# Value products of two steps issued together, ahead of the second step's transposes, in two attentions

## The edit

The value products of step n-1 no longer follow the transposes and extra work of step n. At every even n from 2 on, those of n-2 and n-1 are issued together, after the scores of n+1 and before the transposes of n. The last two follow the loop. The other engines' programs are unchanged.

```diff
@@ first attention
             if n + 1 < NSTEPS:
                 a_scores(n + 1)
+            if n and n % 2 == 0:
+                if n == 2:
+                    pe.wait_ge(a.q_main, G)
+                weigh_tile(a, n - 2, TT)
+                weigh_tile(a, n - 1, TT)
             for h in range(HG):
                 turn(a, n, h, take_a("p", n, h), TT)
...
-            if n == 1:
-                pe.wait_ge(a.q_main, G)
-            if n:
-                weigh_tile(a, n - 1, TT)
         turn_recips(a, TT - 1, take_a("r", TT - 1), TT - 1)
+        weigh_tile(a, NSTEPS - 2, TT)
         weigh_tile(a, NSTEPS - 1, TT)
@@ second attention
             if n + 1 < NSTEPS:
                 b_scores(n + 1)
+            if n and n % 2 == 0:
+                if n == 2:
+                    pe.wait_ge(rope_read, G + 1)
+                for m in (n - 2, n - 1):
+                    weigh_tile(b, m, B_TILES[m // G] + 1)
             if n == NSTEPS - 1:
                 turn_recips(b, TT - 1, take_b("r", TT - 1), B_TILES[TT - 1])
...
-            if n == 1:
-                pe.wait_ge(rope_read, G + 1)
-            if n:
-                weigh_tile(b, n - 1, B_TILES[(n - 1) // G] + 1)
+        weigh_tile(b, NSTEPS - 2, B_TILES[TT - 1] + 1)
         weigh_tile(b, NSTEPS - 1, B_TILES[TT - 1] + 1)
```

## What the kernel has to compute

```python
# first attention: x is (8, 512, 512), 16 heads of 32, keys and values from ctx (8, 512, 512)
attn = softmax(einsum('bhqd,bhkd->bhqk', q, k) * SCALE)
out  = einsum('bhqk,bhkd->bhqd', attn, v)
x    = x + tanh(g_xattn) * (out.transpose(0, 2, 1, 3).reshape(B, Nq, C) @ W_proj + b_proj)

# second attention: 16 heads of 64 (32 plain + 32 rotary), causal, values are the 32 plain columns
att = einsum('bhqd,bhkd->bhqk', q, k) / sqrt(64.)
att = softmax(where(tril(ones((t, t))), att, -inf))
y   = einsum('bhqk,bhkd->bhqd', att, v)
x   = x + y.transpose(0, 2, 1, 3).reshape(b, t, H * D) @ Wo

# then a mixture of experts (top 2 of 8, and one shared expert), in float32
```

## Where the time went without the edit

| | before |
|---|---|
| timed runs, us | 394.19, 405.65, 407.54 (median 405.65) |
| profiled execution, us (its span) | 393.06 (391.3) |
| TensorE matmuls busy | 354.7 us, 91% |
| VectorE busy | 198.4 us, 51% |
| ScalarE busy | 174.4 us, 45% |
| granted TensorE clock, mean of the slowest core | 0.973 |
| value products L1287, all | 29.2 us |

### One profiled run, no edit

How to read it: one execution, slowest core, us unless ns; L and a number is a source line. 1 busy time by engine, 2 the same in 40 slices (tenths; PEclk the granted TensorE clock), 3 DMA queues, 4 the chain that set the end, 5 groups by cost and what they waited for, 6 DMA issues and landing times.

```text
span 391.3 us, 7557 instructions; the slowest of 8 cores (385.3 to 391.3 us)
## 1 busy us (share of the span) xinstructions
PE 354.7 (91%) x2986; PEld 247.4 (63%) x2986; DVE 198.4 (51%) x469; ACT 174.4 (45%) x440; POOL 148.6 (38%) x123
## 2 busy tenths in 40 slices
PE   2789999999999999999999888999869999999980
PEld 2668776766677799766767666799634444444430
DVE  0572088889798634257775755544923335111110
ACT  2523499858676402456775656231111223322220
POOL 3157380165462214517962511104411343452331
PEclk9999999999999999999999999986989999999996
DMA  7892032000000000032961001950296545546523
GB/s 170 280 299 87 0 111 109 2 2 2 2 3 3 2 26 4 2 107 95 294 259 50 30 2 43 314 210 0 87 243 209 90 78 102 90 79 102 80 30 50
DMA packets 8545, 36.62 MB, mean 94 GB/s; under 512 B 1264, under 2 KB 1280, under 8 KB 6464
## 3 DMA queue, kind: packets, MB, share of 16 engines
q1 hardware_dynamic: 4320, 26.70, 20.8%
q0 software_dynamic: 3616, 8.41, 13.0%
q10 hardware_dynamic: 576, 1.05, 0.7%
HBM read 30.12 MB, written 6.03 MB: 92 GB/s over the span
## 4 chain that ended last, share of the span: by engine, by line
PE 54%; DMA 20%; ACT 11%; DVE 8%; issue 4%; POOL 2%; SPq 1%; POOLq 1%; DVEq 0%
PE banks L91 18%; DMA out<-probT,cs 10%; PE banks L1275 7%; PE banks L1303 6%; DMA probT<-rows_table,cs 5%; ACT prob L649 5%; DMA x_tok<-in_x 4%; PE banks L1322 4%; ACT probT L644 3%; PE banks L1469 3%; PE banks L1287 3%; PE banks L1602 2%; PE banks L1472 2%; PE banks L1295 2%; PE banks L1582 2%
## 5 line engine op out<-in xcount | busy, mean ns | idle before, releaser
L849 DVE TENSOR_REDUCE neg_max<-banks 128x1 f32<-128x512 f32 (+3 forms) x128 | 71.4, 581 | 39.9 <-PE banks L1322 22.0
L649 ACT ACTIVATE prob<-banks,neg_max 128x512 f32<-128x512 f32 (+3 forms) x128 | 77.3, 612 | 10.2 <-DVE neg_max L849 9.8
L1582 PE MATMUL banks<-raw,probT 128*128 128x512 f32 (+1 forms) x120 | 55.9, 609 | 1.2 <-ACT probT L772 1.2
L1275 PE MATMUL banks<-ident,prob 128*128 128x128 f32 x416 | 55.3, 279 | 1.2 <-ACT prob L649 0.2
L1275 PEld LDWEIGHTS banks<-ident,prob 128*128 128x128 f32 x416 | 44.4, 140 | 17.2 <-ACT prob L649 7.7
L644 ACT ACTIVATE probT<-banks 128x512 f32<-128x512 f32 (+3 forms) x64 | 33.3, 520 | 36.2 <-PE banks L1275 36.1
L550 POOL DMA_INDIRECT out<-probT,cs x15 | 23.9, 1595 | 54.3 <-ACT probT L785 37.9
L91 PE MATMUL banks<-xT,arena 128*128 128x256 f32 (+1 forms) x276 | 42.4, 310 | 0.0
L91 PEld LDWEIGHTS banks<-xT,arena 128*128 128x128 f32 x276 | 37.6, 190 | 4.6 <-issue 2.0
L854 DVE COPY probT<-banks 128x512 f32<-128x512 f32 (+3 forms) x64 | 37.1, 581 | 2.6 <-PE banks L1275 2.4
L1582 PEld LDWEIGHTS banks<-raw,probT 128*128 128x128 f32 x120 | 22.3, 196 | 24.2 <-issue 22.6
(11 more groups left out here) (199 smaller groups left out, 531.1 us busy)
## 6 DMA issues: line engine op xcount, KB each, us to landing
raw<-in_routed SPq DMA_DIRECT2D x8, 1536.0 KB, 16.3
stage<-in_Wq SPq DMA_DIRECT2D x2, 1024.0 KB, 5.7
stage<-in_ctx SPq DMA_DIRECT2D x1, 1024.0 KB, 6.4
prob<-in_W_k SPq DMA_DIRECT2D x2, 512.0 KB, 10.6
v<-in_W_v SPq DMA_DIRECT2D x1, 1024.0 KB, 14.8
x_tok<-in_x SPq DMA_DIRECT2D x1, 1024.0 KB, 16.9
stage<-in_W_q SPq DMA_DIRECT2D x2, 512.0 KB, 18.5
stage<-in_W_proj SPq DMA_DIRECT2D x1, 1024.0 KB, 17.8
```

The lines of the kernel that those rows point to most:

```text
L649: nc.scalar.activation(prob[:, n % 2, h, 0:width], at[:, 0:width], ACT.Exp, bias=neg_max[:, n % 2, h:h + 1], accum_out=exp_sum[:, t, head_ ...
L849: nc.vector.tensor_reduce(neg_max[:, n % 2, h:h + 1], at[:, 0:width], AX_X, ALU.max, negate=True).then_inc(s.max_done, 1)
L1275: last = pe.transpose(to[:, cols(k)], prob[:, n % 2, h, cols(k)], ident[:])
L1582: last = pe.matmul(bank[2 + k % 2], x_cols[:, k % 2, c], block_weights(k, c * C), start=(c == 0), stop=(c == KC - 1))
```

## On the chip

Run time went up by 5.7%.

| | before | after |
|---|---|---|
| timed executions, us | 394.03, 394.19, 405.65, 407.54 | 415.45, 417.38, 417.40, 427.40 |
| median, us | 399.92 | 417.39 |
| ratio, 95% interval | | 1.0574 [1.0507, 1.0642] |
| span of the slowest core, us | 391.3 (core 0) | 415.6 (core 7) |
| spans of all cores, us | 385.3 to 391.3 | 409.3 to 415.6 |

The change made the kernel 5.7% slower, about 23 us.

The account below looks back on a forecast made before the run. TensorE was taken to bound both attentions, with ScalarE and VectorE nearly as full at full width. Exposed products of 14 and 10 us, less some 4, gave net +20 us on 394.19: 414 us, range 404 to 429.

Parts of the forecast that it names:

- the wait for ScalarE's move out of a bank: First attention: value products fill the gap until ScalarE's move releases the next scores; without them it stays about as long.
- The steps with extra work: Behind transposes that also turn reciprocals, project or turn rows, VectorE frees a bank about one product later: little protection.
- 14 us in the first attention: First attention: 14 value products at about 1.0 us each are exposed on TensorE's path, 14 us.
- 10 in the second: Second attention: exposed products, 0.82 us for 24 matmuls, scaled to one to four key tiles, about 10 us.
- 4 us for fewer changes of shape and a little cover: Set against the 24 us: some 4 us from fewer changes of matmul shape and a little cover by extra work.

## Afterwards

### Why the prediction was right, and the term that it lacked

**What the value products covered.** The prediction said that they filled the wait for ScalarE's move out of a bank, and that this wait would stay when they left. It did, and this is the main cause of the 23 us. With each value product cut to one key tile (about 20 us of TensorE's work less), the old order gained about 3 us (394.3 to 391.7 us), and the new one 17 us (416.7 to 400.0 us). With the products in the new place but one step's at a time the kernel took 417.0 to 418.8 us, so the place costs and not the pairing. In the kernel before, TensorE's waits for this move were 1.2 us in the first attention and 1.5 us in the second. The lines are of its core 7 (us in total, times, longest) and of its page (busy time, mean ns of one, idle before):

```profile
PE banks L1469 <- ACT probT L644: 1.5, 5, 0.5
...
L1322 PE MATMUL banks<-raw 32*128 32x512 f32 x128 | 19.8, 639 | 1.2 <-ACT probT L644 1.2
```

and of core 7 and the page of the kernel after:

```profile
PE banks L1471 <- ACT probT L644: 7.4, 8, 1.3
...
L1322 PE MATMUL banks<-raw 32*128 32x512 f32 x128 | 24.4, 639 | 8.8 <-ACT probT L644 8.8
```

The waits grew by 13.5 us in both attentions, 7.6 of them in the first. There the score blocks (L1322) also take 4.6 us more, from 19.8 to 24.4: they start with one head and then wait for a bank that VectorE frees, which the page counts as busy. With 3.2 us for the clock, below, this makes 15.4 of the first attention's 15.9 us. The Trainium skill, "TensorE: Matmul & The Clock Gate", section "Architectural detail: the array is 16× 32×32, not 1× 128×128", says that ScalarE and VectorE take their instructions strictly in order. The trace agrees: on core 7 of the kernel after, one such move came at 117.20, behind two exponentials, though its transposes had been done by 116.69.

ScalarE's move ends this wait, but it isn't the only limit. With the move one exponential earlier, and VectorE's moves behind three maxima, TensorE's idle time in a plain step fell from 1.17 to 0.69 us, yet the kernel took 416.3 us: waits for VectorE came in its place, and the score blocks of the first attention stand as 27.7 us instead of 24.4.

**The steps with extra work.** The prediction said that they would be little protected, since a bank is freed about one product later by VectorE. In the first attention the stretch from the turned reciprocals to the next transposes is 2.96 us with and without the products in it, that from the turned rows to the end of the scores 3.56 and 3.55 us, and that from the projection to the block behind the next scores 4.99 and 4.90.

**The sum.** Predicted were 14 us in the first attention and 10 in the second for the exposed products. With one step's products at a time in the new place, a core whose clock stayed full lost 13.6 and 9.9 us, so both were sized well. The prediction took off 4 us for fewer changes of shape and a little cover. With pairs, core 0 lost 7.8 us in the second attention at full clock, so pairing gave some 2 us back there. In the first attention, two cores at the same granted clock, 0.98, took 101.1 us with pairs and 102.0 with one step's products at a time, 0.9 us back. So about 3 us came of the 4. In the first attention they fit the change of shape: two blocks of 32 products take 2 x 1.02 us up to the next block's start, one of 64 takes 1.89. What gave the 2 us in the second wasn't traced.

**The step that was missing: the clock.** The prediction had no term for the granted clock. It was 1.00 in the first attention of every core of the kernel before, and 0.97 to 0.98 in the kernel after. The windows of 2 us on core 7 (start:end, length, TensorE busy, weight loads, VectorE, ScalarE, GpSimd, granted clock, DMA):

```profile
94.00:96.00 2.00, 0.82 (x4) 0.35 (x3) 2.00 (x4) 1.91 (x7) 2.00 (x1) 1.00 0.00 0
96.00:98.00 2.00, 2.00 (x28) 1.11 (x30) 1.42 (x3) 0.76 (x3) 0.30 (x1) 0.84 0.00 0
98.00:100.00 2.00, 2.00 (x44) 1.98 (x40) 0.00 (x0) 0.00 (x0) 0.00 (x0) 0.50 0.00 0
100.00:102.00 2.00, 2.00 (x28) 1.60 (x20) 0.17 (x1) 0.61 (x2) 0.00 (x0) 0.80 0.03 8
102.00:104.00 2.00, 1.84 (x40) 1.37 (x38) 1.94 (x4) 2.00 (x6) 0.00 (x0) 1.00 0.00 0
```

The clock fell to 0.50, the 1.2 GHz level, right after a stretch in which TensorE was mostly idle. A pair of value products then ran mostly at the low level, and once more 27 us later:

```profile
124.51 3.53 PE L1287 MATMUL banks<-probT,v 128*32 128x128 f32 x64
```

At full clock the same 64 take 1.95 us (112.80 on the same core), so each of the two dips cost 1.6 us, 3.2 in the first attention. The kernel with one step's products at a time agrees: its first attention took 100.4 us on cores at 1.00 and 102.0 on cores at 0.98. In the second attention core 7 had 0.96 and took 90.8 us, core 0 had 1.00 and took 88.1, so 2.7 us more went there on core 7 and none on core 0. The Trainium skill, same page, section "A second HAM failure mode: psum-queue depth-cycling", tells of a bf16 kernel in which short idle times between groups of matmuls make this clock swing between its half and its full rate. The trace shows such a swing here, 1.00 to 0.50 and back to 1.00 in the window from 102.00 us; but idle times alone don't settle when it comes, as the last part shows.

So +20 us was forecast and +23 us came, 414 and 417.4 us. At full clock the two attentions of the kernel after would have grown by about 12.9 and 7.8 us, 20.7 in all, which is what the prediction summed up; the clock, left out, added 3 to 6 us. That the total came as near as 3 us is in part luck, since the time from the last value product to the end differs by up to 5 us between cores of the kernel before (138.8 to 143.9). The clock isn't the main cause: with the products in the new place, both attentions of one core grew by 23.5 us in all at full clock.

### What to carry to other kernels

Before moving work on the busiest engine, ask what ends the wait behind it: where the next block starts at the moment another engine frees its buffer, the work in between is nearly free, however busy the engine's row looks. Move it only to a place with such a wait of its own. And a shorter version of the moved work, tried in both places, tells in two runs whether it was covered.

### What the runs showed of the hardware

The granted clock can fall to 0.50 in the middle of an attention, and each time costs about 1.6 us. On core 7 of the kernel after it fell twice in the first attention, both times behind a step that also turns rows, with an idle time of TensorE of 1.17 or 1.18 us in it and another of 1.17 in the step before. The same idle times do not always bring it: with one step's products at a time in the new place, cores 3, 6 and 7 had them too and kept 1.00 over the first attention, while the other five had 0.98. What decides between the cores stays open.

Four heads' scores of 512 columns, 8 matmuls in all, take 1.14 us when all banks are free. The row says 1.79 or 2.05 us when one head starts and the others wait for their banks: 0.65 and 0.91 us of wait that stand as busy time.
